# A residual GNN layer pair on one core: the dense step's element-wise work dealt anew over the engines, edge coefficients of two tiles at once, and every engine program written out without loops

**Profiler page.** The page is one execution under the profiler, slowest core; times in us unless marked ns, Lnnn a source line. Parts: engine busy times, 40 slices in busy tenths (PEclk is TensorE's granted clock), DMA queues, the critical chain, the costliest instruction groups (busy, mean ns, idle before and its releaser), DMA issues. The chain is left out here.

```text
span 982.7 us, 24831 instructions
## 1 busy us (share of the span) xinstructions
PE 903.4 (92%) x6322; PEld 749.0 (76%) x6322; DVE 835.9 (85%) x3370; ACT 610.9 (62%) x2194; POOL 767.8 (78%) x798
## 2 busy tenths in 40 slices
PE   4789999999999999999999888885699999999992
PEld 3678888888888888888888777764588888888882
DVE  6989999999999999999999898885278888888883
ACT  2168888888888988888888987775212212222121
POOL 5589889888988988998997277777747777777753
PEclk9699999999999999999999999997699999999996
DMA  7236666665665656656565332321101111111110
GB/s 197 79 124 198 190 193 193 193 194 190 197 187 192 201 185 195 197 189 192 195 191 184 132 113 82 96 84 46 47 19 41 42 46 44 48 48 46 50 38 24
DMA packets 80164, 125.38 MB, mean 128 GB/s; under 512 B 15661, under 2 KB 31239, under 8 KB 79990
## 3 DMA queue, kind: packets, MB, share of 16 engines
q1 hardware_dynamic: 62838, 94.59, 29.7%
q0 software_dynamic: 15744, 29.71, 10.6%
q10 hardware_dynamic: 1536, 0.56, 0.3%
HBM read 56.85 MB, written 70.48 MB: 130 GB/s over the span
## 5 line engine op out<-in xcount | busy, mean ns | idle before, releaser
L462 PE MATMUL ps<-w_cen,xT 128*128 128x128 f32 x1768 | 274.3, 292 | 0.0
L462 PEld LDWEIGHTS ps<-w_cen,xT 128*128 128x128 f32 x1768 | 225.2, 195 | 51.3 <-issue 51.3
L558 PE MATMUL ps<-work,w_cen 128*128 128x256 f32 x784 | 183.7, 388 | 0.0
L654 ACT ACTIVATE work<-work,st 128x128 f32<-128x128 f32 x394 | 164.3, 486 | 31.0 <-DMA x_table<-work,scat_i 30.8
L558 PEld LDWEIGHTS ps<-work,w_cen 128*128 128x128 f32 x784 | 145.9, 191 | 23.4 <-issue 0.2
L685 ACT COPY xT<-ps 128x256 f32<-128x256 f32 x49 | 18.2, 372 | 205.3 <-PE ps L566 184.7
L514 PE MATMUL ps<-w_cen,work 128*128 128x128 f32 x984 | 135.1, 281 | 3.7 <-ACT outb L669 3.6
L628 ACT COPY xT<-ps 128x640 f32<-128x640 f32 (+1 forms) x123 | 82.6, 672 | 88.8 <-PE ps L498 88.8
L357 POOL DMA_INDIRECT out_rows<-outb,scat_i x98 | 98.7, 1007 | 48.6 <-issue 28.9
L1014 DVE TENSOR_TENSOR work<-ps,xT 128x1024 f32<-128x1024 f32 x98 | 118.6, 1212 | 18.4 <-PE ps L573 18.3
L357 POOL DMA_INDIRECT x_table<-work,scat_i x98 | 102.1, 1042 | 36.7 <-issue 29.2
(11 more groups left out here) (139 smaller groups left out, 1704.4 us busy)
## 6 DMA issues: line engine op xcount, KB each, us to landing
rows<-in_x SPq DMA_DIRECT2D x97, 256.0 KB
x_table<-work SPq DMA_DIRECT2D x97, 256.0 KB
out_rows<-outb SPq DMA_DIRECT2D x97, 256.0 KB, 2.2
x_dst_table<-x_dst SPq DMA_DIRECT2D x98, 64.0 KB, 3.1
rows<-x_dst_table SPq DMA_DIRECT2D x24, 256.0 KB
y_root<-in_type_line SPq DMA_DIRECT2D x12, 192.0 KB
rows<-in_x,src_i POOLq DMA_INDIRECT x98, 3.6
x_dst<-in_x,dst_i POOLq DMA_INDIRECT x98, 3.5
```

Source lines behind the costliest of these rows:

```text
L462: last = pe.matmul(bank[:, cols(m, m + 1)], xT[:, 1 - b, m, :], w_cen[:, w, :], start=False, stop=not edge, skip_group_check=True)
L558: last = pe.matmul(MT[b][:, 0:PAIR * D], w_cen[:, W_BASE + m, :], prod[:, b, m, :, :].rearrange("p t d -> p (t d)"), start=(m == 0), stop= ...
L654: last = nc.scalar.activation(x1[:, b, m, :], hn[:, (c - 4) % SLOTS, m, :], ACT.Identity, bias=st[:, 3, m:m + 1], scale=st[:, 7, RES + m:R ...
```

**Old kernel.**

| | us |
|---|---|
| median of the timed runs | 984.1 |
| the profiled execution | 984.44 |
| its span in the trace | 982.7 |

**Task.**

```python
# layer 0: every edge, then every node
edge = x[src] * (1.0 + softplus(coeff_raw) * edge_weight[:, None])
pooled = relu(layer_norm(edge @ pool_w + pool_b, ln_pool_g, ln_pool_b))
aggregate = maximum(segment_max(pooled, dst, num_segments=50000), 0.0)
h = concatenate([x, aggregate], axis=-1) @ final_w + final_b
x = _layernorm(x + relu(layer_norm(h, ln_final_g, ln_final_b)))
# layer 1: 16 relations from 8 bases, mean over the edges of a destination
coeff = comp[edge_type]
aggs = [segment_sum(x[src] * coeff[:, b:b + 1], dst, 50000) for b in range(8)]
agg = stack(aggs, axis=1) / maximum(deg, 1.0)[:, None, None]
out = concatenate([agg.reshape(50000, -1), x], axis=1) @ weight.reshape(-1, 128) + bias
return _layernorm(x + out)
```

**Patch.**

- GpSimd no longer writes a block of `x1` and no longer adds the edge beta; it scales the gathered source rows by the edge's factor before they are transposed. Its gathers run a step further ahead, and the gathers of source rows and of `x1_table` no longer carry a bounds check.
- TensorE multiplies by `final_w` once, into two banks in turn. The edge bias and the edge beta are added by small products with a row of ones.
- ScalarE squares the products with an accumulated sum, for the dense and the edge statistics; it no longer scales the output.
- VectorE loses the statistics of the products, the edge row `hp` and the one 512-wide scaling; it gains four scalings with gamma, the scaling of the output and a block of `x1`.
- In the pairs one coefficient product serves both tiles (256 columns), four bases to a half, and the halves are interleaved with the products with the bases.
- All loops (`run_steps`, `Fori`) are gone; every step is written out with constants.

The diff, cut to its core. Of the longer programs only what the new ones hold is shown (the old ones stand above).

```diff
+            def gather(rows_of, table, columns, t):
+                return pool.indirect_dma_start(rows_of, None, table, by(columns, t))
             def gather_src(t):
                 slot = t % SLOTS
+                gather(rows[:, slot, SRC, :], x[:, :], src_i, t).then_inc(src_in[slot], 16)
             def gather_dst(t):
                 slot = t % SLOTS
                 indirect(x_dst[:, slot, :], None, x[:, :], by(dst_i, t)).then_inc(dst_in[slot], 16)
...
+            def scale_src(t):
+                slot = t % SLOTS
+                pool.wait_ge(src_in[slot], 16 * (t // SLOTS + 1))
+                r = rows[:, slot, SRC, :]
+                pool.tensor_tensor(r, r, e_scale[:, t:t + 1].broadcast_to([P, D]), ALU.mult).then_inc(S["scaled"], 1)
...
-                if pool_shares(s, 4):
-                    pool.wait_ge(S["dve_m"], s - 3)
-                    need(pool, S["pe_c"], s - 5)
-                    if is_dense(s, 6):
-                        pool.wait_ge(x1_stored[b], 16 * since(0, s, 4 + b, 2))
-                    pool.tensor_scalar(x1[:, b, CH - 1, :], hn[:, (s - 4) % SLOTS, CH - 1, :],
-                                       st[:, 7, ROOT - 1:ROOT], st[:, 3, CH - 1:CH], ALU.mult, ALU.add) \
-                        .then_inc(S["pool_x"], 1)
-                if s == 1:
-                    pool.wait_ge(S["vectors_in"], 16 * 3)
-                if is_tile(s, 1):
-                    pool.wait_ge(S["dve_te"], s)
-                    q = pooled[:, b, :]
-                    pool.tensor_tensor(q, q, vec_raw[:, BET_P, :], ALU.add).then_inc(S["pool_p"], 1)
-                if is_dense(s, 1):
-                    pool.wait_ge(S["dve_t"], s)
-                    h = hn[:, (s - 1) % SLOTS, :, :]
+                if s == 3:
+                    pool.wait_ge(S["vectors_in"], 16 * 4)
+                if is_dense(s, 3):
+                    pool.wait_ge(S["dve_t"], s - 2)
+                    h = hn[:, (s - 3) % SLOTS, :, :]
                     pool.tensor_tensor(h, h, vec_raw[:, BET_F:BET_F + 1, :].broadcast_to([P, CH, D]),
                                        ALU.add).then_inc(S["pool_b"], 1)
-                if is_tile(s, -2):
-                    t = s + 2
-                    need(pool, S["pe_a"], s - 1)
+                if is_tile(s, -3):
+                    t = s + 3
+                    if t >= SLOTS:
+                        pool.wait_ge(dst_stored[t % SLOTS], 16 * since(t, t % SLOTS, SLOTS))
+                    gather_dst(t)
+                    need(pool, S["pe_a"], s)
                     gather_src(t)
-                    if t >= SLOTS:
-                        pool.wait_ge(dst_stored[t % SLOTS], 16 * since(0, t, t % SLOTS, SLOTS))
-                    gather_dst(t)
+                if is_tile(s, -1) and s > 0:
+                    scale_src(s + 1)
...
                 if is_group(c, 6):
                     pe.wait_ge(S["act_c"], s - 5)
+                    if is_dense(c, 8):
+                        pe.wait_ge(S["dve_o"], s - 7)
+                    elif c >= 8:
+                        pe.wait_ge(S["act_o"], s - 7 - DENSE)
                     for m in range(CH):
+                        last = pe.matmul(Y[b][:, cols(m, m + 1)], x1T[:, b, m, :], w_cen[:, W_ROOT, :],
                                          start=True, stop=True, skip_group_check=True)
                     last.then_inc(S["pe_d"], 1)
...
+                if is_group(c, 1):
+                    pe.wait_ge(S["act_a"], s)
+                    need(pe, S["dve_t"], s - 2)
+                    pe.matmul(H[1 - b], ones3[:, :], bias3[:, :], start=True, stop=False, skip_group_check=True)
+                    for m in range(CH):
+                        last = pe.matmul(H[1 - b][:, cols(m, m + 1)], xT[:, 1 - b, m, :], w_cen[:, W_TOP, :],
+                                         start=False, stop=is_dense(c, 1), skip_group_check=True)
+                        if not is_dense(c, 1):
+                            last = pe.matmul(H[1 - b][:, cols(m, m + 1)], agg_now[:, 1 - b, m, :],
+                                             w_cen[:, W_BOT, :], start=False, stop=True, skip_group_check=True)
+                    last.then_inc(S["pe_b"], 1)
+                if is_tile(c, 2):
+                    pe.wait_ge(S["dve_te"], s - 1)
+                if is_tile(c, 4):
+                    pe.wait_ge(S["dve_scan"], s - 3)
+                if is_tile(c, 3):
+                    if c == 3:
+                        pe.wait_ge(S["beta_ready"], 1)
+                    pe.wait_ge(S["dve_te"], s - 2)
+                    pe.matmul(PT, edge_beta3[:, :], ones3[:, :], start=True, stop=False, skip_group_check=True)
+                    pe.matmul(PT, pooled[:, 1 - b, :], ident[:, :], start=False, stop=True, skip_group_check=True) \
+                        .then_inc(S["pe_cp"], 1)
+                if is_tile(c, 1):
+                    pe.matmul(HE, ones3[:, :], pool_bias3[:, :], start=True, stop=False, skip_group_check=True)
+                    pe.matmul(HE, xT[:, 1 - b, SRC, :], w_cen[:, W_POOL, :],
+                              start=False, stop=True, skip_group_check=True).then_inc(S["pe_e"], 1)
...
+                def coefficients(at, h):
+                    for m in range(HALF):
+                        last = pe.matmul(CB[h][:, cols(PAIR * m, PAIR * (m + 1))], comp_rep[:, h * HALF + m, :],
+                                         onehot[:, bass.ds(at * PAIR * P, PAIR * P)], start=True, stop=True,
+                                         skip_group_check=True)
+                    last.then_inc(S["pe_cb"], 1)
+                def bases(first, last):
+                    for m in range(first, last):
+                        if m == HALF - 1:
+                            pe.wait_ge(S["dve_prod"], 2 * (s - 1))
+                        done = pe.matmul(MT[b][:, 0:PAIR * D], w_cen[:, W_BASE + m, :],
+                                         prod[:, b, m, :, :].rearrange("p t d -> p (t d)"),
+                                         start=(m == 0), stop=(m == NB - 1), skip_group_check=True)
+                    return done
                 if 0 <= c - 2 < PAIRS:
+                    pe.wait_ge(S["dve_prod"], 2 * (s - 1) - 1)
                     need(pe, S["dve_sum"], s - 4)
+                    bases(0, HALF)
+                if 0 <= c - 1 < PAIRS:
+                    coefficients(s - 1, 1)
+                if 0 <= c - 2 < PAIRS:
+                    bases(HALF, NB).then_inc(S["pe_m"], 1)
                 if c < PAIRS:
                     need(pe, S["act_g"], s)
+                    pe.wait_ge(x1_in[slot], 16 * PAIR * since(c + SLOTS, slot, SLOTS))
                     for n in range(PAIR):
                         last = pe.transpose(GT[:, cols(n, n + 1)], rows[:, slot, n, :], ident[:, :])
                     last.then_inc(S["pe_g"], 1)
+                if c < PAIRS:
+                    need(pe, S["dve_prod"], 2 * (s - 1) + 1)
+                    coefficients(s, 0)
...
+                def squared(bank, kind):
+                    for m in range(CH):
+                        last = nc.scalar.activation(junk[:, kind * CH + m, :], bank[:, cols(m, m + 1)], ACT.Square,
+                                                    accum_out=squares[:, b, kind * CH + m:kind * CH + m + 1])
+                    return last
+                if is_group(c, 5):
+                    act.wait_ge(S["pe_c"], s - 4)
+                    need(act, S["pe_d"], s - 6)
+                    nc.scalar.activation(x1T[:, 1 - b, :, :].rearrange("p c d -> p (c d)"), VT, ACT.Identity,
+                                         bias=one[:, 0:1]).then_inc(S["act_c"], 1)
+                if 2 <= c <= GROUPS + 3:
+                    act.wait_ge(S["dve_q"], s - 1)
+                    if is_group(c, 5):
+                        act.wait_ge(S["act_x"], s - 4)
+                    nc.scalar.activation(st[:, 7, :], st[:, 6, :], ACT.Sqrt).then_inc(S["act_q"], 1)
+                if is_dense(c, 6):
+                    act.wait_ge(S["pe_d"], s - 5)
+                    squared(Y[b], 1).then_inc(S["act_y"], 1)
+                elif is_group(c, 6):
+                    act.wait_ge(S["pe_d"], s - 5)
+                    nc.scalar.copy(y_root[:, bass.ds((s - 6 - DENSE) * CH * D, CH * D)], Y[b]) \
+                        .then_inc(S["act_o"], 1)
+                if is_group(c, 4):
+                    act.wait_ge(S["act_q"], s - 1)
+                    act.wait_ge(S["dve_m"], s - 3)
+                    need(act, S["pe_c"], s - 5)
+                    if is_dense(c, 6):
+                        act.wait_ge(x1_stored[b], 16 * since(c, 4 + b, 2))
+                    elif is_group(c, 6):
+                        act.wait_ge(x1_scattered[b], 16 * CH * since(c, DENSE + 4 + (b + DENSE + 4) % 2, 2))
+                    for m in range(X1_ACT):
+                        last = nc.scalar.activation(x1[:, b, m, :], hn[:, (c - 4) % SLOTS, m, :], ACT.Identity,
```

(107 more changed lines are left out.)

**Effect.** The kernel now needs 2.4% less time.

The kernel after takes 959.78 us, the median of 8 runs (956.61 to 963.67), beside 983.87 us (982.9 to 984.92) for the kernel before in 8 runs. The ratio is 0.9757, 95% interval 0.974 to 0.9774: 24 us less. The profiled execution took 957.67 us, with a span of 955.9 us against 982.7 us, 26.8 us less.

What follows compares the result with a forecast made beforehand. GpSimd was taken to bound the dense steps, with VectorE the limit afterwards, and GpSimd's indirect transfers the pairs: 984 - 17 (dense steps) - 5 (pairs) = 962 us, 8 in 10 between 938 and 984.

Steps and rivals of the forecast that it cites:

- 17 us were forecast for the dense steps: 98 dense steps: each shortens by 0.17 us, from about 5.2 to 5.03 us, giving 17 us.
- What bounded the step before: Dense steps before: GpSimd sets the pace, busy about 4.7 of 5.2 us; VectorE (93% busy) and TensorE (98%) follow closely.
- 3.5 us of GpSimd's idle time in 300: Dense steps before: GpSimd waits for another engine for 3.5 us in 300; nearly all its idle time is issue.
- TensorE's saving: Dense steps: TensorE loses four products and a bias product and gains two small ones, over 1 us less.
- The size of GpSimd's saving: Dense steps: GpSimd loses the 0.95 us of `x1`, keeps a small add in exchange for a scaling, drops to about 4.3 us.
- VectorE's new term: Dense steps: VectorE becomes the limit, losing and gaining about 2.1 us; 4.9 us at its present busy share, 5.03 with waits.
- The `x1` block was priced: Dense steps: VectorE gains one more operation for `x1`, counted with the 0.34 us scalings and 0.68 us output in about 2.1 us.
- the waits for ScalarE that were added: Dense steps: VectorE's waits for ScalarE's square root lengthen the step from 4.9 to 5.03 us.
- ScalarE's work: Dense steps: ScalarE trades the four output scalings for five squares, about the same.
- the step that failed: Stage of pairs: GpSimd's four indirect transfers set the 5.3 us period; cheaper gathers save 0.1 us a pair, 5 us for 49.
- The 0.3 us that one coefficient product for two tiles was to save on TensorE: Stage of pairs: merging the coefficient products saves TensorE some 0.3 us that nothing waits for.
- Loops: Whole kernel: loops cost GpSimd nothing now, as it has none, so no gain was counted.

**Why the prediction was right.**

- **Time.** 962 us was forecast, between 938 and 984; 959.78 was measured. The total is closer than its terms, which is luck in part: 17 us were forecast for the dense steps, 5 for the pairs and nothing for the rest, and up to the first scatter of `x1` 23.3 us came, in the pairs 0.9, in the groups between 2.7. The main cause of the gain is that in 98 dense steps the limit moved from GpSimd (a median of 5.20 us a step, with TensorE's stream at 5.12 just behind) to VectorE (4.92 us, busy for 467.4 of 470 us). Those 23.3 us are most of the 26.8 by which the traces differ. That VectorE sets the pace after is shown by a run: with GpSimd's beta add cut to a quarter, which shortened one operation of VectorE by 0.255 us, the step fell by another 0.2 us.
- **What bounded the step before.** The prediction named GpSimd, with VectorE and TensorE close behind. It read 3.5 us of GpSimd's idle time in 300 as waits; the row puts only 1.2 of them to another engine. With GpSimd's beta add alone cut to a quarter in the kernel before, the step fell only to 5.12 us (975.9 us), where TensorE stood; with the second dense product alone taken away it fell to 5.03 (973.5 us), where GpSimd's `x1` operation, which waits for a sum on VectorE, became 0.125 us shorter; with both, to 4.98 (965.7 us). So the gain needs both parts, the lighter GpSimd and the lighter TensorE. The prediction counted TensorE's saving but gave it no role; GpSimd's cut alone gave 9 us.
- **The size of GpSimd's saving.** It was taken as the 0.95 us of its `x1` operation. That operation takes 0.44 us undisturbed, measured with it put back into the kernel after; the other half microsecond was waiting for VectorE. With it put back the kernel took 967.8 us, where 980 to 992 was expected from the 0.95. There the wait had moved to GpSimd's gather of destination rows, 1.525 us against 1.118 in the kernel after: it now started during VectorE's sum of two SBUF tensors.
- **VectorE's new term.** Its sum, 4.9 us, and 5.03 with waits lie on both sides of the measured mean of 4.98, but terms in it are off. The `x1` block was priced like the 0.344 us row and took 0.595 us, because it has two inputs in SBUF and runs beside GpSimd's add; the waits for ScalarE that were added hardly came (the median step is 4.92 us; every eighth takes 5.5, with the mask of the edge types on VectorE). With GpSimd's add shortened the block took 0.340 us, the mean step 4.80 and the kernel 941.1 us, so the rest of the sum was about 0.1 us too high. The errors cancel. ScalarE's work was forecast to stay about the same; it rose from 393.7 to 446.7 us of 470, and it stands close behind VectorE.
- **What the trace of before could have told.** GpSimd's `x1` operation stood at 950 ns, while another of the same shape, on the same engine in the same step, took 446; the groups by line of before, 100 to 400 us:

```profile
L389 POOL TENSOR_TENSOR pooled<-pooled,vec_raw 128x128 f32<-128x128 f32 x58 | 25.9, 446 | 0.0
```

  The Trainium skill, in "SBUF — State Buffer", section "Who interferes with whom", says that a VectorE instruction with two SBUF inputs contends with a GpSimd instruction that reads SBUF, and that whichever starts first keeps the other waiting. The traces agree on both sides: 0.95 against 0.44 us on GpSimd, 0.595 against 0.340 and 0.778 against 0.151 us on VectorE. VectorE's output scaling, with one input in PSUM, runs beside the same GpSimd add in 0.669 us, as the 0.68 us expected of it.
- **The pairs: the step that failed.** 5 us were forecast from cheaper gathers on GpSimd, 0.9 came. A gather without its bounds check takes 0.98 instead of 1.03 us, about the 0.1 us that was taken for the two of a pair, and GpSimd's period did fall from 5.30 to 5.20 us. But the period of the stage was TensorE's, 5.34 us before and 5.32 after: the chain that ended last runs over TensorE's rows for 98.9% of 700 to 900 us before and for all of it after, and GpSimd, once it had caught up, waited for ScalarE's output rows. No run changed TensorE's part of this stage; this is read from the traces. The 0.3 us that one coefficient product for two tiles was to save on TensorE, "that nothing waits for", would have counted, but they do not exist. The timelines of before and of after:

```profile
801.34 0.62 PE L573 MATMUL ps<-onehot,comp_rep 48*128 x8
```

```profile
803.58 0.61 PE L525 MATMUL ps<-onehot,comp_rep 48*128 48x256 bf16 x4
```

  Eight products of 128 columns and four of 256 take the same time, and the next weight load follows 0.55 us after their start before and 0.54 after.
- **Loops.** The forecast gave nothing for them. With the kernel before written out alone the time was 987.1 against 985.1 us, ratio 1.0012 with an interval that holds 1. Whether the new order needs it was not tried.
- **Not forecast.** The head of the kernel is 2.8 us slower up to the ninth step, and the groups with scatters 2.7 us faster; why the groups are faster stays open. In the head GpSimd now issues the gather of destination rows before that of source rows, and at 22.94 us it has waited 4.85 us for a store to free the buffer, while TensorE stands 7.57 us for the scaled rows; the link is read from the trace, no run tested it. The pace of TensorE is a rival: eight dense products took 2.08 us until about 50 us in the kernel after, while before they took 1.16 us from 20 to 28 us and again from 49 us.

**What to carry to other kernels.**

When several engines are within a few per cent of each other, one cut can show little more than the next limit: lay down each engine's busy time and issue gaps for a step, and count the gain down to the second and third. Before taking an operation's mean as its price on another engine or in another order, compare it with its like per element; an odd mean is often a wait for a neighbour, and it stays behind or moves when the operation does. An engine with time to spare can still set the pace, if its operations overlap those of the busy engine and hold them up.

A period belongs to an engine only if that engine's own rows repeat with it: two engines at 5.30 and 5.34 us look alike in one round, and only the slower one is worth a change.

**What the runs showed of the hardware that was not expected.**

- GpSimd and VectorE hold each other up, by whoever starts first: the 128x128 operation on GpSimd took 0.95 us beside VectorE's 512-wide sum and 0.44 apart from it; VectorE's operation on four columns took 0.778 us beside GpSimd's add and 0.151 apart from it; its 128x128 operation 0.595 and 0.340.
- GpSimd's indirect gather is held up too: begun during VectorE's sum of two SBUF tensors it took 1.55 us and ended 0.91 to 0.94 us after that sum; begun before the sum it took mostly 1.05 us.
- Four bf16 products with 256 moving columns and eight with 128 both took 0.61 to 0.62 us of TensorE, and the next weight load followed 0.54 to 0.55 us after their start.
- A bounds check on an indirect gather of 128 rows costs 0.05 us of GpSimd (1.025 and 0.979 us); the 0.30 us of issue before it stays.
